# Single-head cross-attention: key weights moved from the context to the query

### What does this kernel compute?

```python
x = x + _L2_xattn_ref(_layernorm(x, axis=-1), ctx_512, ctx_512, Wq, bq, Wk, bk, Wv, bv)

def _L2_xattn_ref(query, key, value, Wq, bq, Wk, bk, Wv, bv):
    q = jnp.einsum('bld,de->ble', query, Wq) + bq     # 100 x 128
    k = jnp.einsum('bld,de->ble', key, Wk) + bk       # 1444 x 128
    v = jnp.einsum('bld,de->ble', value, Wv) + bv
    scores = jnp.einsum('bqe,bke->bqk', q, k)
    attn = jax.nn.softmax(scores, axis=-1)
    return jnp.einsum('bqk,bke->bqe', attn, v)
```

### What was edited?

The key weights and the key bias are packed transposed, as 65 columns. The query is multiplied with them (64 rows and one row that carries the product with the bias), and the scores are the product of that with the context columns, to which a row of ones is added. The keys and their tile go. The three banks they held are used for turned probabilities, one bank for each round, and the turned x, the query and the new product get a bank of their own. ScalarE copies out rounds 0 and 2, VectorE round 1. TensorE's list is put in another order: all twelve transposes, the turned x of the next sequence, the attended rows with the query between, the new product, the output, and then the next scores, which wait for the exp of the present ones and no longer for the addition to X.

```diff
 def pack_cross_single(w, pre):
+    keys_turned = np.concatenate([w[p + "Wk"].T, w[p + "bk"][:, None]], axis=1)
...
-        yT = [st.sb(f"ctxT{b}", [C_CTX, S_CTX]) for b in range(2)]
+        yT = [st.sb(f"ctxT{b}", [C_CTX + 1, S_CTX]) for b in range(2)]
...
-        k_ps, s_ps = st.ps("keys", [128, 3 * 512]), st.ps("scores", [128, 3 * 512])
-        t_ps, o_ps = st.ps("turned", [128, 512]), st.ps("attended", [128, 512])
+        q_ps, s_ps = st.ps("queries", [128, 512]), st.ps("scores", [128, 3 * 512])
+        t_ps, o_ps = st.ps("turned", [128, ROUNDS, 512]), st.ps("attended", [128, 512])
...
     (sync)
-                    sp.wait_ge(keys_made.sem, keys_made.at(b, 2))
+                    sp.wait_ge(scores_made.sem, scores_made.at(b))
...
     (vector, body)
                 if after:
-                    copy_turned(b - 1, 1)
+                    copy_turned(b - 1)
                 if more:
                     normalise(b + 1)
-                if after:
-                    copy_turned(b - 1, 2)
-                if more:
                     copy_x(b + 1)
...
+            nc.vector.memset(t_ps[:, ROUNDS - 1, :], 0.0)
+            for i in range(2):
+                nc.vector.memset(yT[i][C_CTX:C_CTX + 1, :], 1.0)
...
     (tensor)
+            def query_of_context(b):
+                pe.wait_ge(q_ready.sem, q_ready.at(b))
+                nc.tensor.matmul(q_ps[0:C_CTX + 1, qk_at], w("wk_and_bk_turned"), qT[:, :], start=True, stop=True).then_inc(qk_made.sem, 1)
+
+            def scores(b, i):
+                pe.wait_ge(cols_loaded[i].sem, cols_loaded[i].at(b - i, 15))
+                pe.wait_ge(qk_ready.sem, qk_ready.at(b))
                 for bank in range(3):
                     cut = key_cut(bank)
-                    nc.tensor.matmul(k_ps[:, cut], w("wk"), yT[i][:, cut], start=True, stop=True).then_inc(keys_made.sem, 1)
+                    last = nc.tensor.matmul(s_ps[0:T, cut], qk[:, :], yT[i][:, cut], start=True, stop=True)
+                last.then_inc(scores_made.sem, 1)
...
-            def middle(b, i, more):
-
-                pe.wait_ge(outer_copied.sem, outer_copied.at(b))
-                turn(i, 1)
-                pe.wait_ge(ctx_loaded[i].sem, ctx_loaded[i].at(b - i, 31))
-                attend(i, 0)
-                pe.wait_ge(middle_copied.sem, middle_copied.at(b, 0))
-                turn(i, 2)
-                attend(i, 1)
-                pe.wait_ge(middle_copied.sem, middle_copied.at(b, 1))
-                if more:
-                    turn_x(b + 2)
-                attend(i, 2).then_inc(attended.sem, 1)
-                if more:
-                    pe.wait_ge(xT_ready.sem, xT_ready.at(b + 2))
-                    query(b + 2)
-                    pe.wait_ge(q_ready.sem, q_ready.at(b + 2))
+            def use(b, i, more):
+
+                for r in range(ROUNDS):
+                    turn(i, r)
+                if more:
+                    turn_x(b + 2)
+                pe.wait_ge(ctx_loaded[i].sem, ctx_loaded[i].at(b - i, 31))
+                pe.wait_ge(outer_copied.sem, outer_copied.at(b, 0))
+                attend(i, 0)
+                if more:
+                    query(b + 2)
+                pe.wait_ge(middle_copied.sem, middle_copied.at(b))
+                attend(i, 1)
+                pe.wait_ge(outer_copied.sem, outer_copied.at(b, 1))
+                attend(i, 2).then_inc(attended.sem, 1)
+                if more:
+                    query_of_context(b + 2)
+                values(b)
...
             def body(b, i, after, more):
-                pe.wait_ge(keys_ready.sem, keys_ready.at(b))
-                pe.wait_ge(q_ready.sem, q_ready.at(b))
-                if after:
-                    pe.wait_ge(exp_done.sem, exp_done.at(b - 1))
-                for bank in range(3):
-                    cut = key_cut(bank)
-                    last = nc.tensor.matmul(s_ps[0:T, cut], qT[:, :], kT[:, cut], start=True, stop=True)
-                last.then_inc(scores_made.sem, 1)
-                if after:
-                    turn(1 - i, 0)
-                if more:
-                    keys(b + 1, 1 - i)
                 if after:
-                    middle(b - 1, 1 - i, more)
-                    values(b - 1)
-                    pe.wait_ge(out_read.sem, out_read.at(b - 1))
+                    use(b - 1, 1 - i, more)
...
+                pe.wait_ge(exp_done.sem, exp_done.at(b))
+                if more:
+                    scores(b + 1, 1 - i)
+                if after:
+                    pe.wait_ge(out_read.sem, out_read.at(b - 1))
...
     (scalar)
+                act.wait_ge(qk_made.sem, qk_made.at(b))
+                nc.scalar.copy(qk[:, :], q_ps[0:C_CTX + 1, qk_at]).then_inc(qk_ready.sem, 1)
...
             def body(b, i, after, more):
                 if after:
                     copy_turned(b - 1)
-                if more:
-                    copy_keys(b + 1)
```

More of the change, by code:

```diff
@@ L1391, in pack_cross_single @@
     p = f"{pre}_"
-    return [(n.lower(), w[p + n]) for n in ("Wq", "Wk", "Wv")] + [(n, w[p + n][:, None]) for n in ("bq", "bk")] + [("bv", w[p + "bv"][None, :])]
+    keys_turned = np.concatenate([w[p + "Wk"].T, w[p + "bk"][:, None]], axis=1)
+    return [("wk_and_bk_turned", keys_turned), ("wq", w[p + "Wq"]), ("wv", w[p + "Wv"]), ("bq", w[p + "bq"][:, None]), ("bv", w[p + "bv"][None, :])]
 def cross1_stage(core, name, packed):
@@ L1406, in cross1_stage @@
         y = [st.sb(f"ctx{b}", [128, CHUNKS, C_CTX]) for b in range(2)]
-        yT = [st.sb(f"ctxT{b}", [C_CTX, S_CTX]) for b in range(2)]
+        yT = [st.sb(f"ctxT{b}", [C_CTX + 1, S_CTX]) for b in range(2)]
         p = [st.sb(f"probs{b}", [T, S_CTX]) for b in range(2)]
-        kT = st.sb("kT", [128, S_CTX])
         xn = st.sb("xn", [T, C])
@@ L1412, in cross1_stage @@
         qT = st.sb("qT", [128, T])
+        qk = st.sb("q_of_ctx", [C_CTX + 1, T])
         pT = st.sb("probsT", [128, CHUNKS, T])
@@ L1417, in cross1_stage @@
         oT = st.sb("oT", [C_CTX, T])
-        k_ps, s_ps = st.ps("keys", [128, 3 * 512]), st.ps("scores", [128, 3 * 512])
-        t_ps, o_ps = st.ps("turned", [128, 512]), st.ps("attended", [128, 512])
+        q_ps, s_ps = st.ps("queries", [128, 512]), st.ps("scores", [128, 3 * 512])
+        t_ps, o_ps = st.ps("turned", [128, ROUNDS, 512]), st.ps("attended", [128, 512])
+        x_at, q_at, qk_at = (slice(128 * n, 128 * n + T) for n in range(3))
         sem = st.semaphore
@@ L1423, in cross1_stage @@
         xn_ready, x_turned, xT_ready, q_made, q_ready = (sem(n) for n in ("xn_ready", "xT_made", "xT_ready", "q_made", "q_ready"))
-        keys_made, keys_ready, scores_made, max_ready, exp_done = sem("keys_made", 3), sem("keys_ready"), sem("scores_made"), sem("max_ready"), sem("exp_done")
-        turned, outer_copied, middle_copied = sem("probsT_made", ROUNDS), sem("outer_copied"), sem("middle_copied", ROUNDS - 1)
+        qk_made, qk_ready, scores_made, max_ready, exp_done = sem("keys_made"), sem("keys_ready"), sem("scores_made"), sem("max_ready"), sem("exp_done")
+        turned, outer_copied, middle_copied = sem("probsT_made", ROUNDS), sem("outer_copied", 2), sem("middle_copied")
         attended, weighed, oT_made, oT_ready, out_made, out_read = (sem(n) for n in ("attended_made", "attended_weighed", "oT_made", "oT_ready", "out_made", "out_read"))
@@ L1448, in load_columns @@
             def load_columns(b, i):
-                sp.dma_start(yT[i][:, :], core.ctx_cols[bass.ds(b, 1), :, :].rearrange("a c s -> (a c) s")).then_inc(cols_loaded[i].sem, 16)
+                sp.dma_start(yT[i][0:C_CTX, :], core.ctx_cols[bass.ds(b, 1), :, :].rearrange("a c s -> (a c) s")).then_inc(cols_loaded[i].sem, 16)
             def load_rows(b, i):
@@ L1480, in copy_x, with copy_turned @@
                 dve.wait_ge(x_turned.sem, x_turned.at(b))
[L1481 to L1485, removed]
+                nc.vector.tensor_copy(xT[:, :], q_ps[:, x_at]).then_inc(xT_ready.sem, 1)
+            def copy_turned(b):
+                dve.wait_ge(turned.sem, turned.at(b, 1))
+                nc.vector.tensor_copy(pT[:, 4:8, :], t_ps[:, 1, 0:4 * T].rearrange("p (c t) -> p c t", c=4)).then_inc(middle_copied.sem, 1)
             def weigh(b, i):
@@ L1495, in finish @@
                 dve.wait_ge(oT_made.sem, oT_made.at(b))
-                nc.vector.tensor_copy(oT[:, :], t_ps[0:C_CTX, 0:T]).then_inc(oT_ready.sem, 1)
+                nc.vector.tensor_copy(oT[:, :], t_ps[0:C_CTX, 0, 0:T]).then_inc(oT_ready.sem, 1)
                 dve.wait_ge(out_made.sem, out_made.at(b))
@@ L1523, in _ @@
             turns(body)(dve)
-            for r in range(1, ROUNDS):
-                copy_turned(NB - 1, r)
+            copy_turned(NB - 1)
             weigh(NB - 1, 1)
@@ L1531, in _, with turn_x, query @@
             w.wait(pe)
-            def keys(b, i):
+            def turn_x(b):
+                pe.wait_ge(xn_ready.sem, xn_ready.at(b))
```

(73 more changed lines are left out.)

### Where does the old version spend its time?

One profiled execution on the slowest core, in us unless ns is written; L12 is line 12 of the kernel. 1 busy time (PEld: TensorE's weight loads), 2 busy tenths in 40 slices (PEclk: granted clock), 3 DMA queues, 4 the chain that ended last, 5 costly groups with the idle time before them and its releaser, 6 DMA issues. The chain is left out here.

```text
span 4809.5 us, 70210 instructions
## 1 busy us (share of the span) xinstructions
PE 3992.3 (83%) x23824; PEld 2048.0 (43%) x23824; DVE 2657.8 (55%) x6059; ACT 1827.2 (38%) x2835; POOL 1000.2 (21%) x994
## 2 busy tenths in 40 slices
PE   5768699999997858999987787786668699999984
PEld 2334344444443333444434445544435344444442
DVE  5756556665644446666645553335546555555546
ACT  2254244444433214554542331223344244444433
POOL 5845222222210021111103300000036110011001
PEclk9889799999997858999998997887789699999996
DMA  1000101010100020000000000121000000000000
GB/s 41 0 6 1 34 27 36 26 29 27 34 29 13 8 25 11 11 8 12 11 21 3 1 5 3 35 49 24 16 9 1 34 21 20 30 20 20 20 17 7
DMA packets 121023, 89.85 MB, mean 19 GB/s; under 512 B 104735, under 2 KB 110175, under 8 KB 119775
## 3 DMA queue, kind: packets, MB, share of 16 engines
q1 hardware_dynamic: 120798, 86.92, 6.6%
HBM read 65.51 MB, written 20.86 MB: 18 GB/s over the span
## 5 line engine op out<-in xcount | busy, mean ns | idle before, releaser
L1956 DVE TENSOR_REDUCE L_cross_score_max_parts<-L_cross_scores 128x1 f32<-128x512 f32 (+1 forms) x1344 | 815.1, 652 | 563.8 <-PE L_cross_scores L2105 555.6
L2222 ACT ACTIVATE L_cross_expsT<-L_cross_scoresT 128x800 f32<-128x800 f32 x768 | 608.3, 835 | 745.3 <-PE L_cross_scoresT L2122 745.1
L2122 PE MATMUL L_cross_scoresT<-L_cross_q,L_cross_keys 64*128 64x400 f32 x3072 | 616.2, 510 | 32.8 <-DMA L_cross_q<-L_cross_max_by_tile 30.7
L2131 PE MATMUL L_cross_attended<-L_cross_expsT,L_cross_z 128*64 128x400 f32 x3072 | 601.5, 513 | 0.0
L2479 DVE TENSOR_REDUCE L_cross_score_max_parts<-L_cross_scores 128x1 f32<-128x512 f32 (+1 forms) x672 | 410.3, 652 | 222.5 <-PE L_cross_scores L2581 216.5
L2714 ACT ACTIVATE L_cross_expsT<-L_cross_scoresT 128x800 f32<-128x800 f32 x352 | 275.5, 835 | 290.3 <-PE L_cross_scoresT L2596 290.3
L2105 PE MATMUL L_cross_scores<-L_cross_keys_half,L_cross_q_half 64*128 64x512 f16 (+1 forms) x1344 | 339.0, 378 | 29.4 <-DVE L_cross_score_max_parts L1956 19.7
L2122 PEld LDWEIGHTS L_cross_scoresT<-L_cross_q,L_cross_keys 64*128 64x128 f32 x3072 | 284.8, 189 | 180.4 <-issue 65.3
L2131 PEld LDWEIGHTS L_cross_attended<-L_cross_expsT,L_cross_z 128*64 128x64 f32 x3072 | 186.7, 136 | 231.1 <-issue 186.4
L2105 PEld LDWEIGHTS L_cross_scores<-L_cross_keys_half,L_cross_q_half 64*128 64x128 f16 x1344 | 92.1, 93 | 435.3 <-DVE L_cross_score_max_parts L1956 299.7
L174 POOL TENSOR_TENSOR L_cross_x_norm_rstd<-L_cross_x_norm_var_eps,_cross_x_norm_minus_half 100x1 f32<-100x1 f32 x48 | 26.7, 556 | 955.5 <-DVE L_cross_x_norm_var_eps L147 955.5
(11 more groups left out here) (703 smaller groups left out, 6740.5 us busy)
## 6 DMA issues: line engine op xcount, KB each, us to landing
L_cross_keys_in_dram<-L_cross_keys SPq DMA_DIRECT2D x16, 768.0 KB, 3.5
L_cross_keys<-L_cross_keys_in_dram SPq DMA_DIRECT2D x16, 768.0 KB
L_cross_ctxT<-ctx_cols SPq DMA_DIRECT2D x32, 361.0 KB, 4.1
L_cross_ctx<-ctx_rows SPq DMA_DIRECT2D x32, 352.0 KB
L_cross_z_in_dram<-L_cross_z SPq DMA_DIRECT2D x16, 384.0 KB, 4.7
L_cross_z<-L_cross_z_in_dram SPq DMA_DIRECT2D x16, 384.0 KB
weights<-L_experts_weights_in SPq DMA_DIRECT2D x1, 3095.0 KB, 10.4
weights<-L_experts_weights_in SPq DMA_DIRECT2D x1, 2562.5 KB, 9.5
```

The costliest lines, as they stand in the source:

```text
L1956: nc.vector.tensor_reduce(top3[:, at, k:k + 1], s_ps[s][:, 0:width], AX.X, ALU.max).then_inc(s_read.sem, 1)
L2122: last = nc.tensor.matmul(t_ps[n % 2][:, s, 0:GROUP], keys[i][on, c * 128:(c + 1) * 128], q[i][on, f * GROUP:(f + 1) * GROUP], start=True, ...
L2131: last = nc.tensor.matmul(o_ps[64 * s:64 * s + 64, 0:GROUP], z[i][:, c, 0, :], p[n % 4][:, s, :], start=(c == 0), stop=(c == STEPS_UNIT - 1))
L2222: nc.scalar.activation(p[n % 4][:, :, :], t_ps[n % 2][:, :, 0:GROUP], ACT.Exp, scale=scale).then_inc(exp_done.sem, 1)
```

### How long did it take before?

| what | value |
|---|---|
| median of 3 runs | 4807.97 us |
| the profiled execution | 4811.65 us, span 4809.5 us |
| TensorE matmul busy, whole span | 3992.3 us (83%) |
| VectorE / ScalarE / GpSimd busy, whole span | 2657.8 (55%) / 1827.2 (38%) / 1000.2 us (21%) |
| mean granted TensorE clock, whole span | 0.892 of full |
| the steady turns of this stage, 3096 to 3306 us: TensorE busy | 182.16 of 210 us |
| VectorE / ScalarE busy in them | 72.17 / 61.61 us |
| granted TensorE clock in them | 0.85 |

### Faster or slower?

The edit cost 0.59% of the run time.

| | before | after |
|---|---|---|
| median | 4800.36 us (10 runs, 4793.37 to 4817.22) | 4833.37 us (10 runs, 4820.23 to 4841.18) |
| ratio to before, with its 95% interval | 1 | 1.0059 (1.0045 to 1.0073) |
| span of the profiled execution | 4809.5 us | 4830.6 us |
| the stage, from the end of the last addition to X of the stage ahead of it to the end of its own last | 248.4 us | 275.7 us |
| a turn, from the starts of the first and the last exp | 14.03 us | 16.21 us |

The kernel became slower by 0.59%, some 28 us; the two medians lie 33.0 us apart, 0.69%, within the interval. The stage accounts for it: it is 27.3 us longer in the trace.

The account below looks back on a forecast made before the run. TensorE's queue was taken to set each turn: 9.3 us to the next scores, scores at 1.2 GHz making 13.7, plus 0.5: 14.2 us. Fifteen turns add 3 us, stage ends return about 3: 4808 us, range 4780 to 4832.

Parts of the forecast that it names:

- likeliest case: Whole kernel: 4808 us, from turns of 14.2 us instead of 14.03 and shorter ends of the stage.
- slower by over 0.3%: Whole kernel: the outcome of ending over 0.3% slower than before, given a chance of 0.31.
- The step that failed: Scores in each turn: expected again almost all at 1.2 GHz, 4.36 us; without a clock loss, 2.7 us.
- the normalised query: Between scores and turned x: the normalised query rows begin 3.8 us after the maximum over the scores starts, 4.0 before.
- Turned x, attended rows and query: TensorE behind the wait for the normalised query: turned x, attended values and query take 3.3 us per turn.
- the 0.5 us added for slower attended rows: Attended values: the new wait brings 1.2 GHz into part of them, 0.5 us more per turn.
- the new product and the output: End of each turn on TensorE: the weighing and the output take 2 us before the next scores.
- The way to slower: Each turn: the wait puts attended values wholly at 1.2 GHz beside the scores, 15.5 us, kernel 4828 us; slower 0.31.
- the new wait: TensorE after the twelve transposes: idles over 2 us per turn for the normalised query, formerly covered by the key projection.
- The ends of the stage: Start and end of the stage, outside the fifteen turns: shorter, giving back about 3 us.

### Why was the prediction right in part, and its likeliest case wrong?

The measured time, 4833.37 us, lies 25 us above the 4808 us that were given as likeliest and 1.4 us above the upper end of the range; slower by over 0.3% had a chance of 0.31.

**Main cause.** The change takes the contraction of the scores from 128 rows to 65, and with it the only work of the stage that brought TensorE's clock up. The whole stage then runs at 1.2 GHz: the granted clock of its steady turns falls from 0.85 to 0.50. With the scores of the changed kernel contracted over 128 rows again, from columns loaded twice, the key bias left out and nothing else put back, the clock was 0.71, the turn 14.19 instead of 16.21 us, and the kernel took 4798.6 us, the same as before within the measurement. With the scores of the old kernel cut to 64 rows, and nothing else changed, it lost its clock as well, 0.50, and took 4907.45 us in one run, beside 4804.52 us.

**The step that failed.** The prediction let the scores run near 1.2 GHz, and only part of the attended rows. It took for granted that the new scores would then bring the clock back, as the old ones did: it put them at the 4.36 us of the scores of 128 rows, and, without a loss of clock, at the 2.7 us of the key projection, a matmul with 64 rows that ran at 2.4 GHz. That row showed that such a matmul can run at 2.4 GHz right behind scores of 128 rows. It did not show that it can bring the clock there, and the first key projection of the stage, 5.15 us unbroken at 0.50, showed one that did not.

**The sum, term by term.** In a turn of the changed kernel, scores of 4.93 us stood against 4.36 in the forecast. The forecast had the normalised query begin 3.8 us after the maximum; in the trace it is 3.33 us, and counted from the end of the scores to the turned x, TensorE's side of it, 3.97 us: that term was right to within half a microsecond. Turned x, attended rows and query came to 4.92 us, against 3.3, or 3.8 with the 0.5 us added for slower attended rows; from there to the next scores, with the new product and the output, passed 2.56 us, against 2. That makes 16.38 us. The forecast's terms make 14.0; its 14.2 holds 0.2 us more ahead of the scores (9.3 for terms that make 9.1), for which it names nothing. The attended rows and the query hold the largest part of the miss, because 1.2 GHz covered all of them. With the 128 rows back the turn was 14.19 us, the number forecast, but that is in part luck: in it the clock was up in other pieces than the forecast had it.

**The way to slower** was named as attended rows and scores both at 1.2 GHz, 15.5 us per turn and 4828 us. What happened is that and more, since nothing was left at 2.4 GHz. But the reason given for it, the new wait, was not what did it: with the wait taken away at 65 rows TensorE worked 11.6 us on end, and the clock stayed at 0.50. That 4828 us comes within 6 us of the measured time is luck as far as the reason goes.

**The wait** of about 1.8 us for the normalised query, which the key projection had covered, was foreseen and is a cost of its own: with the turned x and the query moved behind the attended rows, which takes the wait away, the changed kernel took 4815.31 us, 1.12 us less per turn. That alone does not make up for the clock. Only both together, 128 rows and no wait, came in under the old kernel, with 4781.59 us and 13.39 us per turn.

**The ends of the stage** were put at 3 us less; the trace gives 5.4 us (15 turns cost 32.7 us, the stage is 27.3 us longer). The first exp starts 16.6 us behind the end of the stage ahead instead of 22.4: the first scores, with no keys to be made ahead of them, start 2.9 us sooner, and ScalarE, with no keys to copy, loads its table for the exp before the maximum is there and not behind it.

The Trainium skill, "TensorE: Matmul & The Clock Gate", Part 1, puts the gate down to how busy TensorE was of late. The traces of this case agree in part: after the stretch around the output, with TensorE busy for 1.15 of 3.10 us, the old kernel's clock fell. But the old kernel with 64 rows in the scores was busy for 91% of its steady turns and stayed at 0.50, so that busy time by itself does not tell the clock here; the measurement decides.

### What carries over to other kernels?

Folding a weight into the smaller operand may halve the matmuls and at the same time narrow the contraction of those that stay; look at how many rows the long matmuls keep, since here 128 rows brought the clock to 2.4 GHz and 64 or 65 did not, at the same columns and time. Before work is taken off a busy engine, list what it was covering: here the key projection hid VectorE's way from the scores to the next query. When a busy share stays level while the time grows, read the granted clock of each stretch before looking for waits.

### What was not expected of the hardware?

Unbroken matmuls do not always lift the clock. With 65 rows in the scores, 11.6 us on end (scores, transposes, attended rows, query) stayed at 0.50; with 64 rows in the old kernel a whole stretch of 303 us did, at 91% busy. In both, the transposes (100 rows) and the attended rows (128 rows, 64 columns each) ran in that time as well and did not lift it either. Once the clock is up, a matmul of 64 rows runs at 2.4 GHz: the key projection behind the scores of 128 rows took 2.69 us against 5.18.

Other stages of the trace of the kernel before show how far this reaches. In another cross-attention, 10.1 us of matmuls with 64 rows and nothing else, without a gap, stayed at 0.50. In the stage ahead of this one, matmuls with 100 rows and 100 columns, unbroken, were followed by 2.4 GHz:

```profile
1776.50:1786.60 10.10, 10.10 (x31) 6.96 (x30) 0.34 (x1) 3.50 (x6) 5.81 (x6) 0.50 0.00 0
```

```profile
2998.20:3001.70 3.50, 3.50 (x23) 3.50 (x24) 1.61 (x5) 0.33 (x1) 0.00 (x0) 0.53 0.00 0
3001.80:3005.20 3.40, 2.02 (x22) 1.85 (x21) 2.00 (x7) 0.65 (x2) 0.00 (x0) 1.00 0.00 0
```

So 100 rows can be enough (the same followed at 3043 us), though other stretches of such matmuls in that stage were not followed by it. And behind matmuls of 64 rows the clock did rise where a kernel puts them by turns on the lower and the upper half of the rows, so that two run at a time: eight instructions, each 0.87 us or longer, took 3.04 us together.

```profile
583.39 3.04 PE L2122 MATMUL L_cross_scoresT<-L_cross_q,L_cross_keys 64*128 64x400 f32 x8 [2.19 <-DMA L_cross_q<-L_cross_max_by_tile]
```

```profile
585.10:588.50 3.40, 3.40 (x12) 1.70 (x12) 1.46 (x3) 1.95 (x3) 2.96 (x2) 0.50 0.01 2
588.60:592.00 3.40, 3.40 (x24) 1.39 (x21) 2.45 (x5) 1.43 (x3) 3.26 (x3) 1.00 0.00 0
```

What lies between 65 and 100 rows, and whether rows that hold only zeros would do, was not tried.
